# A new order for the masks' work and the second feed-forward part, and for half 0's statistics in the attention part

**Trace summary.** The page is one execution under the profiler, slowest core; times in us unless marked ns, Lnnn a source line. Parts: engine busy times, 40 slices in busy tenths (PEclk is TensorE's granted clock), DMA queues, the critical chain, the costliest instruction groups (busy, mean ns, idle before and its releaser), DMA issues.

```text
span 428.4 us, 9734 instructions
## 1 busy us (share of the span) xinstructions
PE 359.4 (84%) x4096; PEld 269.8 (63%) x4096; DVE 305.1 (71%) x476; ACT 276.7 (65%) x434; POOL 42.0 (10%) x103
## 2 busy tenths in 40 slices
PE   5499999999998997997478489557599686888996
PEld 3387786678865775987476366333367564566885
DVE  1896578737649979699586968867858696388433
ACT  4789875879689786473322365335676848558973
POOL 5000000000000110002888200000000000000000
PEclk9799999999999999699857799587899898989999
DMA  7900006500000000346100001600000000001001
GB/s 267 330 2 1 3 1 199 146 3 2 1 2 0 1 3 3 108 117 192 37 5 3 3 3 52 222 2 2 0 2 2 2 2 1 0 2 52 2 2 49
DMA packets 14469, 19.49 MB, mean 45 GB/s; under 512 B 1104, under 2 KB 9296, under 8 KB 14416
## 3 DMA queue, kind: packets, MB, share of 16 engines
q1 hardware_dynamic: 14128, 18.68, 13.9%
q10 hardware_dynamic: 288, 0.02, 0.0%
HBM read 17.65 MB, written 1.05 MB: 44 GB/s over the span
## 4 chain that ended last, share of the span: by engine, by line
PE 55%; DVE 27%; ACT 7%; issue 7%; DMA 2%; SPq 0%; DVEq 0%; ACTq 0%
PE ps_a L724 12%; PE ps_a L725 12%; PE ps_a L834 4%; PE ps_d L724 3%; PE ps_d L725 3%; PE ps_a L891 3%; PE ps_a L901 3%; DVE arena L1078 2%; DVE arena L1081 2%; PE ps_d L901 2%; PE ps_a L924 2%; DMA w_in<-in_h 2%; DVE hbuf L1123 2%; PE ps_a L922 2%; PE ps_d L913 2%
## 5 line engine op out<-in xcount | busy, mean ns | idle before, releaser
L724 PE MATMUL ps_a<-acts,w_f 128*128 128x512 f32 x256 | 103.6, 405 | 8.5 <-ACT acts L599 8.5
L725 PE MATMUL ps_a<-acts,w_f 128*128 128x512 f32 x256 | 101.5, 396 | 0.0
L724 PEld LDWEIGHTS ps_a<-acts,w_f 128*128 128x128 f32 x256 | 49.3, 192 | 22.0 <-ACT acts L599 10.2
L725 PEld LDWEIGHTS ps_a<-acts,w_f 128*128 128x128 f32 x256 | 49.2, 192 | 10.7 <-issue 0.7
L599 ACT ACTIVATE acts<-ps_a,vec 128x512 fp32r<-128x512 f32 x64 | 44.7, 698 | 0.0
L1147 DVE TENSOR_TENSOR acts<-gbuf,acts 128x512 fp32r<-128x512 f32 x32 | 21.6, 687 | 24.9 <-ACT acts L599 24.8
L1147 DVE TENSOR_TENSOR acts<-ghbuf,acts 128x512 fp32r<-128x512 f32 x32 | 21.2, 688 | 20.7 <-ACT acts L599 20.7
L596 ACT ACTIVATE gbuf<-ps_a,vec 128x512 f32<-128x512 f32 x32 | 22.3, 697 | 10.2 <-PE ps_a L725 10.1
L834 PE MATMUL ps_a<-xnp,conv_w 128*128 128x512 f32 x108 | 27.3, 407 | 0.0
L596 ACT ACTIVATE ghbuf<-ps_a,vec 128x512 f32<-128x512 f32 x32 | 22.4, 699 | 7.1 <-PE ps_a L725 7.0
L834 PEld LDWEIGHTS ps_a<-xnp,conv_w 128*128 128x128 f32 x108 | 20.2, 188 | 6.0 <-issue 1.4
(11 more groups left out here) (215 smaller groups left out, 788.2 us busy)
## 6 DMA issues: line engine op xcount, KB each, us to landing
toep<-in_fir SPq DMA_DIRECT2D x24, 288.0 KB, 5.4
w_in<-in_h SPq DMA_DIRECT2D x4, 1024.0 KB, 8.0
g_rows<-in_gW SPq DMA_DIRECT2D x4, 640.0 KB, 5.9
w_in<-in_w SPq DMA_DIRECT2D x6, 256.0 KB, 4.5
iobuf<-in_x SPq DMA_DIRECT2D x4, 256.0 KB, 6.1
y<-iobuf SPq DMA_DIRECT2D x3, 256.0 KB, 2.2
toep<-in_taps SPq DMA_DIRECT2D x1, 512.0 KB, 5.1
toep<-in_proj SPq DMA_DIRECT2D x1, 256.0 KB, 7.9
```

The costliest lines, as they stand in the source:

```text
L724: e.matmul(bank, w, hi, start=start, stop=False)
L725: return e.matmul(bank, w, lo, start=False, stop=stop)
```

**Starting point.**

| | before |
|---|---|
| time, median of 3 runs | 432.38 us (431.13 to 432.89) |
| profiled execution, its time | 430.13 us |
| its span in the profile | 428.4 us |
| granted TensorE clock, mean | 0.912 |
| TensorE busy (PE) | 359.4 us, 84% |
| weight loads (PEld) | 269.8 us, 63% |
| VectorE busy (DVE) | 305.1 us, 71% |
| ScalarE busy (ACT) | 276.7 us, 65% |
| GpSimd busy (POOL) | 42.0 us, 10% |

**Reference program.**

```python
x = x + 0.5 * _L0_ffn_ref(_layernorm(x), ...)
x = x + _L0_attn_ref(_layernorm(x), ...)
x = x + 0.5 * _L0_ffn_ref(_layernorm(x), ...)
# FFN
h = silu(_tlin(x, w1_w, w1_s)) * _tlin(x, w2_w, w2_s)
h = gelu(_tlin(h, h1_w, h1_s)); h = gelu(_tlin(h, h2_w, h2_s))
return _tlin(h, w3_w, w3_s)
# attention block
q, k, v = (silu(_dwconv(hs @ W, conv)) for each)
o_d = delta rule in chunks of 32: T = inv(eye - attn); then a scan over the 8 chunks
paths = [three causal filters of v (3, 15, 64 taps), o_d, v]
logits = gelu(concat(hs, stats of the 5 paths) @ gW1 + gb1) @ gW2 + gb2
probs = softmax(logits / tau) * (1 - sum(eps)) + eps          # the masks
o = sum over paths of probs * paths
o = o * rsqrt(mean(o * o) + 1e-05) * norm_w
return o.reshape(b, Ln, D) @ Wo
```

**Change tried.** In the attention block, nine of the inverse's column steps (4 to 12) are done in a step of their own ahead of half 1's Gram matrices, instead of one after each Gram output and the rest later. Two filter steps (`fir[10]`, `fir[11]`) move behind half 0's `yy` and into its `bo` steps. Half 0's last statistics, their turn (transpose) and the first two gate steps come ahead of the squares `sq` 6 and 7 and of half 1's `aq` matrices.

In the second FFN, the turn of half 1's logits and the start of its softmax move from inside the second `up` step to its end. Exp is computed from Tanh of half the argument on ScalarE and three VectorE operations. The reciprocal root of half 1's normalization is computed on VectorE from a bit pattern and three Newton steps instead of one. The products and sums are spread over other places. `down` of tile 0 and the next layer norm come inside `hid2` of tile 1, after its third output; `down` of tile 1 comes between the two `up` steps of tiles 2 and 3, and the outputs of tiles 0 and 1 behind these steps. The functions `mean`, `var_` and `down` hold the lines that stood in the loops before.

```diff
--- before.py
+++ after.py
@@ -23,7 +23,7 @@
 LN_EPS, L2_EPS, RMS_EPS = 1e-5, 1e-6, 1e-5
 HB, G = DH // 2, 2
 NRING = 4
-SPLIT = 4
+SPLIT = (4, 13)
 
 
 def sums(q):
@@ -45,16 +45,16 @@
         elif more:
             s += [("gate", 2, 2), ("gate", 2, 3), ("up", f, a), ("logit", 2, 2), ("logit", 2, 3), ("up", f, b)]
         else:
-            s += [("up", f, a)] + ([("out", f, 0), ("out", f, 1)] if last else []) + [("up", f, b)]
+            s += [("up", f, a)] + ([("down", f, 1)] if last else []) + [("up", f, b)]
         if more and last:
 
             s += [("hid1", f, a), ("hid1", f, b), ("hid2", f, a), ("wo", 2, 2), ("wo", 2, 3), ("hid2", f, b), ("down", f, a),
-                  ("mean", f, 2), ("mean", f, 3), ("var", f, 2), ("var", f, 3), ("down", f, b)]
+                  ("mean", f, 2), ("mean", f, 3), ("var", f, 2), ("var", f, 3)]
         elif more:
             s += [("scan", f, 2), ("hid1", f, a), ("mean", f, a + 2), ("mean", f, b + 2), ("flag", f, 2), ("hid1", f, b),
                   ("var", f, a + 2), ("var", f, b + 2), ("hid2", f, a), ("hid2", f, b)]
         elif last:
-            s += [("hid1", f, a), ("hid1", f, b), ("hid2", f, a), ("hid2", f, b)]
+            s += [("out", f, 0), ("out", f, 1), ("hid1", f, a), ("hid1", f, b), ("hid2", f, a), ("hid2", f, b)]
         else:
             s += [("hid1", f, a), ("mean", 2, 0), ("mean", 2, 1), ("gsum", f, 1), ("hid1", f, b),
                   ("var", 2, 0), ("var", 2, 1), ("hid2", f, a), ("hid2", f, b)]
@@ -76,18 +76,19 @@
     s += [("qkv", 2, 2), ("vproj", 2, 3), ("window", 2, 4), ("window", 2, 5), ("sumsq", 2, 2), ("qkv", 2, 3), ("gram", 2, 0), ("lmat", 2, 0),
           ("window", 2, 6), ("window", 2, 7), ("solve", 2, 0), ("sumsq", 2, 3)]
     fir = [("fir", 2, i) for i in FIR_ORDER]
-    s += fir[0:4] + [("gram", 2, 1), ("lmat", 2, 1), ("solve", 2, 2), ("xt", 2, 0)]
+    s += fir[0:4] + [("solve", 2, 1), ("gram", 2, 1), ("lmat", 2, 1), ("solve", 2, 2), ("xt", 2, 0)]
     s += [("token", 2, i) for i in (0, 1, 4, 5, 8, 9, 2, 3, 6, 7, 10, 11)]
-    s += [("window", 2, i) for i in range(8, 16)] + fir[4:12]
-    s += [("yy", 2, k) for k in range(4)] + [("turn4", 2, 0), ("turn4", 2, 1), ("sq", 2, 0), ("sq", 2, 1)] + sums(0)
+    s += [("window", 2, i) for i in range(8, 16)] + fir[4:10]
+    s += [("yy", 2, k) for k in range(4)] + [fir[10], ("turn4", 2, 0), ("turn4", 2, 1), ("sq", 2, 0), ("sq", 2, 1)] + sums(0)
     s += [("aq", 2, 0), ("r1", 2, 1), ("aq", 2, 1), ("r2", 2, 1), ("aq", 2, 2), ("r3", 2, 1), ("aq", 2, 3), ("sq", 2, 2),
-          ("bo", 2, 0), ("bo", 2, 1), ("sq", 2, 3), ("bo", 2, 2), ("bo", 2, 3)] + sums(2) + [("r1", 2, 3), ("first", 2, 0)]
+          fir[11], ("bo", 2, 0), ("bo", 2, 1), ("sq", 2, 3), ("bo", 2, 2), ("bo", 2, 3)] + sums(2) + [("r1", 2, 3), ("first", 2, 0)]
     beside = {1: [fir[12], ("r2", 2, 3)], 2: [fir[13], ("r3", 2, 3), ("sq", 2, 4)], 3: [fir[14], ("r1", 2, 4)],
               4: [fir[15], ("numbers", 2, 0)], 5: [("r2", 2, 4)], 6: [("r3", 2, 4)], 7: []}
     for n in range(1, NCH):
         s += [("rec", 2, n)] + beside[n]
-    s += [("turn3", 2, 0), ("sq", 2, 5), ("xt", 2, 1)] + [("yy", 2, k) for k in range(4, 8)] + sums(5) + [("turn", 2, 0)]
-    s += [("sq", 2, 6), ("sq", 2, 7), ("aq", 2, 4), ("aq", 2, 5), ("gate", 2, 0), ("gate", 2, 1)] + sums(6) + sums(7)
+    s += [("turn3", 2, 0), ("sq", 2, 5), ("xt", 2, 1), ("yy", 2, 4)] + sums(5) + [("turn", 2, 0)]
+    s += [("yy", 2, k) for k in range(5, 8)] + [("gate", 2, 0), ("gate", 2, 1), ("sq", 2, 6), ("sq", 2, 7)] + sums(6)
+    s += [("aq", 2, 4), ("aq", 2, 5)] + sums(7)
     s += [("aq", 2, 6), ("aq", 2, 7), ("sq", 2, 8), ("logit", 2, 0), ("logit", 2, 1), ("r1", 2, 8), ("r2", 2, 8)]
     half = [None] + [("rec", 2, NCH + n) for n in range(1, NCH)]
     s += [("bo", 2, 4), ("bo", 2, 5), ("lturn", 2, 0), ("soft", 2, 0), ("bo", 2, 6), ("bo", 2, 7), ("r3", 2, 8), ("prob", 2, 0)]
@@ -136,9 +137,15 @@
 LAST_STAT = (5, 9)
 
 
-FILL = {("up", 1, 1): [("lturn", 1)], ("up", 1, 2): [("soft", 1)], ("hid1", 0, 0): [("prob", 1)], ("hid1", 0, 1): [("mul", 2)],
-        ("hid1", 0, 3): [("mul", 3)], ("hid1", 1, 0): [("add", 2)], ("hid1", 1, 1): [("osq", 2), ("add", 3)],
-        ("hid1", 1, 3): [("osq", 3), ("rms", 1)], ("hid2", 0, 1): [("scale", 1)], ("hid2", 1, 1): [("wo", 2), ("wo", 3)]}
+FILL = {("up", 1, 4): [("lturn", 1), ("soft", 1)], ("hid1", 0, 0): [("tanh", 1)], ("hid1", 0, 1): [("prob", 1)],
+        ("hid1", 0, 2): [("mul", 2)], ("hid1", 0, 3): [("mul", 3)], ("hid1", 1, 0): [("add", 2)],
+        ("hid1", 1, 3): [("add", 3)], ("hid2", 0, 0): [("osq", 2), ("rms", 1), ("scale", 1)], ("hid2", 0, 1): [("osq", 3)],
+        ("hid2", 0, 3): [("wo", 2), ("wo", 3)]}
+ACT_FILL, DVE_FILL = ("tanh", "osq"), ("lturn", "soft", "prob", "mul", "add", "rms", "scale", "wo")
+
+NEXT_LN = [(k, 1, i) for k in ("mean", "var") for i in (2, 3)]
+INNER = {("down", 1, 0), *NEXT_LN}
+MAGIC = 0x5F3759DF
...
                 if kind == "soft":
-                    e.wait_ge(S["dve_sub"], i + 1)
-                    e.activation(ex5[:, i], ex5[:, i], ACT.Exp).then_inc(S["act_exp"], 1)
-                    preload(ACT.Gelu if i else ACT.Abs_reciprocal_sqrt)
+                    e.wait_ge(S["dve_sub"], 1)
+                    e.activation(ex5[:, 0], ex5[:, 0], ACT.Exp).then_inc(S["act_exp"], 1)
+                    preload(ACT.Abs_reciprocal_sqrt)
+                elif kind == "tanh":
+
+                    e.wait_ge(S["dve_sub"], 2)
+                    e.activation(ex5[:, 1], ex5[:, 1], ACT.Tanh, scale=0.5).then_inc(S["act_exp"], 1)
                 elif kind == "osq":
                     r = slice(HB * (i % 2), HB * (i % 2) + HB)
                     e.wait_ge(S["summed"], i if i else 1)
                     e.activation(o_sq[:, r], paths[0][:, i // 2, r], ACT.Square).then_inc(S["act_osq"], 1)
                 elif kind == "rms":
-                    e.wait_ge(S["dve_ms"], i + 1)
+                    e.wait_ge(S["dve_ms"], 1)
                     e.activation(rt, var, ACT.Abs_reciprocal_sqrt).then_inc(S["act_rms"], 1)
-                    preload(ACT.Gelu if i else ACT.Sqrt)
+                    preload(ACT.Sqrt)
...
+            def next_norm():
+
+                for s in NEXT_LN[0:2]:
+                    mean(s)
+                preload(ACT.Abs_reciprocal_sqrt)
+                for s in NEXT_LN[2:4]:
+                    var_(s)
...
-                    if s == ("up", 1, 1):
-                        late("soft", 1)
...
                         for k, n in FILL.get((kind, i, m), ()) if f else ():
-                            late(k, n)
+                            if k in ACT_FILL:
+                                late(k, n)
+                        if s == ("hid2", 1, 1) and m == 2:
+                            next_norm()
+                    if s == ("hid2", 1, 1):
+                        preload(ACT.Silu)
...
-                    if s == ("hid2", 1, 1) and m == 1:
+                    if s == ("hid2", 1, 1) and m == 2:
                         wo(2)
                         wo(3)
+                        down(("down", 1, 0), low)
+                        for t in NEXT_LN[0:2]:
+                            mean(t)
+                        for t in NEXT_LN[2:4]:
+                            var_(t)
...
+            def newton(rounds):
+
+                for _ in range(rounds):
+                    own(e.tensor_tensor(t2, rt, rt, ALU.mult))
+                    settle()
+                    own(e.scalar_tensor_tensor(out=t2, in0=t2, scalar=-0.5, in1=var, op0=ALU.mult, op1=ALU.mult))
+                    settle()
+                    own(e.scalar_tensor_tensor(out=rt, in0=t2, scalar=1.5, in1=rt, op0=ALU.add, op1=ALU.mult))
+                    settle()
...
                 elif kind == "prob":
                     e.wait_ge(S["act_exp"], i + 1)
+                    if i:
+
+                        own(e.tensor_scalar(den, ex5[:, 1], -1.0, 1.0, ALU.mult, ALU.add))
+                        settle()
+                        own(e.reciprocal(den, den))
+                        settle()
+                        own(e.scalar_tensor_tensor(out=ex5[:, 1], in0=ex5[:, 1], scalar=1.0, in1=den, op0=ALU.add, op1=ALU.mult))
+                        settle()
...
-                    e.tensor_scalar(var, ms, 1.0 / DH, RMS_EPS, ALU.mult, ALU.add).then_inc(S["dve_ms"], 1)
+                    if i == 0:
+                        e.tensor_scalar(var, ms, 1.0 / DH, RMS_EPS, ALU.mult, ALU.add).then_inc(S["dve_ms"], 1)
+                    else:
+                        own(e.tensor_scalar(var, ms, 1.0 / DH, RMS_EPS, ALU.mult, ALU.add))
+                        settle()
+                        bits, half = var.bitcast(mybir.dt.int32), rt.bitcast(mybir.dt.int32)
+                        own(e.tensor_scalar(half, bits, 1, None, ALU.logical_shift_right))
+                        settle()
+                        own(e.tensor_scalar(half, half, -1, MAGIC, ALU.mult, ALU.add))
+                        settle()
```

(110 more changed lines are left out.)

4 lines of the change are left out of this document (2 added, 2 removed).

**Outcome.** New time over old: 0.9873, so faster.

The kernel takes 426.24 us (median of 6 runs, 424.97 to 428.32) where the kernel before takes 431.91 us (6 runs beside them, 429.36 to 434.85). The ratio is 0.9873, with a 95% interval from 0.9824 to 0.9922: 5.5 us less, and by the interval between 3.4 and 7.6 us.

A forecast was written before the change was run, and what follows sets the result against it. TensorE was taken as the limit before, VectorE as setting the pace after. About 9 us earlier, net 6.5 us, with attention zero, gave 432.4 - 6.5 = about 426 us; predicted 426.0 us, range 420.5 to 430.5 us.

The forecast's parts named there:

- The first and third hole close, as two table loads go and a transpose moves.: Second FFN, first tile pair: TensorE's waits of 3.87 us for Gelu outputs and 2.93 us were expected to close.
- VectorE then sets the pace; it waits about 4 us ahead of the output projection.: Second FFN: with about 3 us added, VectorE paces; TensorE waits about 4 us for the transposed mix before the output projection.
- The 2 us that it was to wait for the mask products: Second FFN: TensorE was expected to wait about 2 us for the mask products, judging by VectorE's durations.
- The second pair starts about 9 us earlier.: Second FFN: the second tile pair's start, at 379.82 us before the change, was to come about 9 us earlier.
- over 2 us: Second FFN: TensorE's expected wait for the next layer norm, which was 2.86 us before the change.
- 2.5 us of it are given back later.: Second FFN: about 1.8 us of moved down projection and waits pushed later reduce the 9 us lead to 6.5 us.
- The attention part counts zero.: Attention part: transposed result about 2 us earlier, half 1's first state about 2 us later on VectorE; counted as zero.

**Why the prediction was right, and where its steps missed.**

The forecast was 426 us, 6.5 us less than the 432.4 us of the kernel before, from the second FFN alone. The kernel takes 426.24 us, 5.5 us less than the kernel before run beside it (431.91 us). The total held. Of its steps some held. Two large ones missed against each other: the second pair's start was counted 3.8 us too early and what is given back behind it 1.9 us too dear. So in the traces the second FFN gained 4.6 us where 6.5 us were forecast, and that the time came within 0.3 us of 426 us is in part luck.

**The main cause.** The gain comes from the second FFN: with the attention part as before and only the second FFN changed, the kernel took 426.86 us, a ratio of 0.9874 against 0.9873 for all. In the first tile pair VectorE had idled while it waited for ScalarE's Gelu outputs, 9.9 us before and 1.0 us after. In the traces, counted from the first projection, the second FFN is 4.6 us shorter. Three parts can be told apart, each from one trace of a kernel:

- 1.5 us: Exp and the reciprocal root leave ScalarE for Tanh and VectorE. With the mask work in its old places these two alone let the output projection start 1.5 us earlier than in the kernel before, as VectorE idled 8.6 us up to that point instead of 13.1 us and had 3.0 us more to do.
- 1.2 us: the new places of the mask work. They bring the output projection forward by another 1.2 us, with VectorE idle for 7.8 us. With the mask work put back in its old places the end came 2.3 us later, but 1.0 us of this arose in the second pair, whose steps are the same, at a lower clock (0.80 instead of 0.89 in its first 13.6 us).
- 1.6 us: the new order of down projection and layer norm. With the old order put back alone, the end came 1.6 us later.

A rest of under half a microsecond is open. So is how much of the gain comes by way of TensorE's clock, which was granted at 0.95 in the pair instead of 0.91, as no run changes the clock alone. The timed runs are too coarse for these parts: with the mask work put back the ratio was 0.9884, with the old order 0.9863, and the intervals of both overlap that of the full change.

**"The first and third hole close, as two table loads go and a transpose moves."** The forecast took the holes on TensorE (3.87, 1.72 and 2.93 us) for the thing to be won. The first hole closed, to 0.28 us, and by both means: with the Exp load gone and the transpose of the logits still inside the second projections it was 2.34 us; with the transpose moved and the two loads around Exp put back, TensorE waited 2.21 us behind them. Inside the projections the transpose holds up VectorE's own products there, and behind them the first Gelu, which starts 21.4 us from the first projection before, 19.9 us with the mask work put back and 17.4 us after. The third hole, behind the root's two loads, is gone too. But closed holes were not time won: TensorE's idle time in the pair fell by 1.2 us only, from 11.8 to 10.5 us, as holes of 3.88 us ahead of the output projection and 3.63 us ahead of the second pair stood in their place.

On the price of a load, the Trainium skill, page "ScalarE: Activation LUTs", section "What ACT_TABLE_LOAD costs", states about 1,283 ns, and the trace agrees with 1.28 us. The same section adds a drain of about 1,380 ns to every switch; here an activation starts 1.29 us after the start of its load (load at 328.63 us, Gelu at 329.92 us), and the measurement decides.

**"VectorE then sets the pace; it waits about 4 us ahead of the output projection."** This held: TensorE waited 3.88 us there. The 2 us that it was to wait for the mask products came to 0.88 us. Leaving out the 3.1 us of arithmetic that replaces Exp and the root brought the output projection and the second pair forward by 3.2 us each. That is also why, with the mask work in its new places, neither replacement gains by itself. With Exp and its two loads put back on ScalarE, the end came 0.1 us later: VectorE waited 1.9 us longer for a Gelu output and had 1.7 us less to do. With the root and its two loads put back, the output projection started 0.6 us later but the end came 1.1 us earlier.

**"The second pair starts about 9 us earlier."** This is the term that was mis-sized: it starts 5.2 us earlier. The wait ahead of the second pair was 3.63 us where "over 2 us" was counted. The output projection's four matmuls took 3.34 us instead of 1.98 us, at a granted clock of 0.57 behind the idle time of 3.88 us, where it was 1.00 before. With the root back on ScalarE, TensorE idled 5.08 us earlier on and not ahead of the output projection; its four matmuls then took 1.88 us at 1.00, and from there to the second pair the kernel took 12.81 us instead of 14.58 us. That is where the 1.1 us of this run come from. The rest of the missing 3.8 us cannot be told apart, as the forecast doesn't say how its 9 us add up.

**"2.5 us of it are given back later."** This missed the other way. The second pair took 49.15 us instead of 48.58 us, 0.6 us more, although 1.8 us of down projection came into it: that work filled holes of 0.26 and 1.36 us between the pair's projections. With the old order put back, a hole of 1.37 us was there again.

**"The attention part counts zero."** The sum held and its parts can be seen in the trace. The transposed inverse came 3.2 us earlier (195.22 us against 198.46 us) where about 2 us were counted, and half 0's turn 5.5 us earlier. VectorE then waited 6.09 us for a square queued on ScalarE behind four gate activations; half 1's first state started 1.0 us earlier where about 2 us later was counted. This is read from one trace of each kernel. No run has the attention change alone, and the attention steps of before took 52.20 us in one execution and 56.08 us in another, at clocks of 0.80 and 0.77. What the change is worth between minus 2.5 and plus 2.5 us stays open.

**What to carry to other kernels.**

A hole on the busiest engine names who released it, not what it is worth; ask which engine's chain runs through all the holes, and count that engine's idle time. Here VectorE's waits for Gelu outputs fell by 8.9 us and TensorE's idle time by only 1.2 us.

Moving work from one engine onto another has to be measured piece by piece, and in the order of steps in which it will stand. Two such moves here, each two table loads against less than 2 us of VectorE, won 1.5 us together in the old order; in the new one, by the traces, one was worth 0.1 us and the other cost 1.1 us.

Small differences need a mark behind which the kernels differ and ahead of which they don't. In two of the runs the gates ahead of the second FFN took 1 us longer at a lower clock (0.66 instead of 0.79 in their first 8 us); counted from the first gate, this would have been put down to what the runs changed behind it. And work that must move later is cheapest in a hole that is known to be there, as the down projection between two projections.

**What the runs showed of the hardware.**

VectorE's reciprocal grows steeply with the row: in the kernel after, the first reciprocal below, over 160 elements, took 1.16 us, and the second, over 32, 0.36 us, while a product or sum with a constant over 160 elements took 0.23 us. From the two, an element costs an estimated (1.16 - 0.36) / 128 = 6.3 ns. By the same working an element of a plain sum or product costs an estimated 1.0 ns, as 160 elements took 0.33 us and 512 took 0.69 us.

```profile
334.22 0.23 DVE L1080 TENSOR_SCALAR arena<-arena 128x160 f32<-128x160 f32 x1
334.49 1.16 DVE L1082 RECIPROCAL arena<-arena 128x160 f32<-128x160 f32 x1
...
336.40 0.36 DVE L1088 RECIPROCAL arena<-arena 128x32 f32<-128x32 f32 x1
336.79 0.33 DVE L1090 TENSOR_TENSOR arena<-arena 128x160 f32<-128x160 f32 x1
...
346.10 0.69 DVE L1108 TENSOR_TENSOR arena<-arena 128x512 f32<-128x512 f32 x1
```

Tanh ran between two Gelu activations with no table load at all: in the kernel after, a Gelu at 330.51 us, Tanh at 332.09 us and the next Gelu at 332.33 us.
